# A scratch clear on GpSimd behind each gather, in place of the waits for products

### What is the reference?

```python
e = jnp.stack([tbl_0[ids[:, 0]], ..., tbl_31[ids[:, 31]]], axis=1)      # 512 x 32 x 64
p, q = e[:, ids_x, :], e[:, ids_y, :]                                   # the 496 pairs of fields
pw = jnp.einsum('bpi,pij->bpj', p, w)
z = jnp.einsum('bpj,bpj->bp', pw, q)
h = jnp.concatenate([z, dense_ctx], axis=1)
h = jnp.maximum(h @ W_top1 + b_top1, 0.0)
h = jnp.maximum(h @ W_top2 + b_top2, 0.0)
y = h @ W_top3
```

### What was edited?

Every gather from number 16 on (counted from 0) is followed by a clear of a 128x256 f32 scratch tile on GpSimd, and GpSimd waits for that clear before it goes on. The wait of each gather for a product of the chunk before is gone; the wait for the multiplies, for room in `emb`, stays.

```diff
+PAUSE = 256
+PAUSE_FROM = 16
...
+        pause = sb("pause", [P, PAUSE])
...
+        paused = sem("gpsimd_paused")
...
             pool.wait_ge(s_idx, 16)
+            n = 0
             for c in range(BCH):
                 for x in range(FIELDS):
-                    if c:
-
-                        pool.wait_ge(u_ready, (c - 1) * NU + x + 1)
                     if c >= EC and x == 0:
 
                         pool.wait_ge(mult_done, (c - EC + 1) * NU)
...
                     ).then_inc(s_emb[c * KP + x // 2], 16)
+                    if c * FIELDS + x >= PAUSE_FROM:
+
+                        n += 1
+                        nc.gpsimd.memset(pause[:], 0.0).then_inc(paused, 1)
+                        pool.wait_ge(paused, n)
                     for b in range((c - 1) * NT, c * NT):
```

### What did one profiled run look like?

The page is one execution under the profiler, slowest core; times in us unless marked ns, Lnnn a source line. Parts: engine busy times, 40 slices in busy tenths (PEclk is TensorE's granted clock), DMA queues, the critical chain, the costliest instruction groups (busy, mean ns, idle before and its releaser), DMA issues.

```text
span 219.1 us, 7208 instructions
## 1 busy us (share of the span) xinstructions
PE 196.3 (90%) x2584; PEld 143.5 (65%) x2584; DVE 174.2 (80%) x160; ACT 150.5 (69%) x1146; POOL 150.2 (69%) x186
## 2 busy tenths in 40 slices
PE   0119999499999989999999999999999999999994
PEld 0008655387669749666888666876877866668983
DVE  0003799559999999999998999979989989897901
ACT  2010257099799957998289896599959978999201
POOL 4777777777777777777777777777768718777300
PEclk9999999979999999999999999999999999999999
DMA  5676657574111111111111111111110000000000
GB/s 194 245 236 221 223 194 238 205 289 153 25 27 33 28 28 29 25 33 24 29 30 28 33 27 25 33 24 31 31 24 4 4 0 3 1 1 3 3 0 3
DMA packets 6437, 15.29 MB, mean 70 GB/s; under 512 B 2689, under 2 KB 2945, under 8 KB 5250
## 3 DMA queue, kind: packets, MB, share of 16 engines
q1 hardware_dynamic: 2306, 10.62, 13.4%
q0 software_dynamic: 4096, 4.20, 9.4%
HBM read 14.82 MB, written 0.00 MB: 68 GB/s over the span
## 4 chain that ended last, share of the span: by engine, by line
PE 78%; POOL 12%; issue 4%; DMA 4%; ACT 1%; DVE 0%; DVEq 0%
PE pu L497 25%; PE pu L489 24%; PE pz L514 13%; POOL emb L291 12%; PE pt L521 6%; PE pt L464 4%; PE pt L533 3%; DMA emb<-in_tbl,idx 3%; PE pu L521 1%; PE pt L543 1%; DMA idx<-in_ids 1%; PE pt L475 1%; PE pu L533 0%; ACT eT L310 0%; ACT h L334 0%
## 5 line engine op out<-in xcount | busy, mean ns | idle before, releaser
L291 POOL DMA_INDIRECT emb<-in_tbl,idx x128 | 120.9, 945 | 41.9 <-issue 30.8
L319 ACT ACTIVATE turned<-turned 128x64 f32<-128x64 f32 x544 | 130.2, 245 | 1.5 <-DVE turned L398 1.5
L319 ACT ACTIVATION_READ_ACCUMULATOR turned<-turned 128x1 f32 x544 | 103.7, 191 | 0.0
L398 DVE TENSOR_TENSOR turned<-pu,emb 128x1024 f32<-128x1024 f32 x64 | 76.0, 1217 | 8.0 <-PE pu L489 7.7
L416 DVE TENSOR_TENSOR prod<-pu,eT 128x1024 f32<-128x1024 f32 x48 | 57.1, 1217 | 25.2 <-PE pu L497 25.1
L497 PEld LDWEIGHTS pu<-eT,ws 64*128 64x128 f32 x1024 | 65.1, 198 | 10.7 <-issue 9.7
L497 PE MATMUL pu<-eT,ws 64*128 64x128 f32 x1024 | 69.3, 287 | 0.0
L489 PE MATMUL pu<-ws,eT 64*128 64x512 f32 x256 | 65.5, 612 | 0.0
L310 ACT COPY eT<-pt 128x128 f32<-128x128 f32 (+1 forms) x28 | 11.2, 398 | 42.7 <-PE pt L464 42.7
L277 POOL TENSOR_TENSOR turned<-turned 128x512 f32<-128x512 f32 (+4 forms) x45 | 27.3, 607 | 11.8 <-DVE turned L398 8.9
L514 PE MATMUL pz<-prod,select 128*32 128x128 f32 x1024 | 31.4, 274 | 0.0
(11 more groups left out here) (24 smaller groups left out, 25.6 us busy)
## 6 DMA issues: line engine op xcount, KB each, us to landing
ws<-in_w SPq DMA_DIRECT2D x8, 1024.0 KB, 4.9
emb<-in_tbl,idx POOLq DMA_INDIRECT x128, 2.4
w1s<-in_w SPq DMA_DIRECT2D x1, 1024.0 KB
zT<-in_dense SPq DMA_DIRECT2D x1, 512.0 KB, 3.4
w2s<-in_w SPq DMA_DIRECT2D x1, 512.0 KB
idx<-in_ids SPq DMA_DIRECT2D x1, 64.0 KB, 1.8
identity<-in_ident SPq DMA_DIRECT2D x1, 64.0 KB, 1.8
w3s<-in_w SPq DMA_DIRECT2D x1, 1.0 KB
```

What stands on the lines that cost most here:

```text
L291: nc.gpsimd.indirect_dma_start(out=emb[:, c % EC, x, :], out_offset=None, in_=tables[x], in_offset=bass.IndirectOffsetOnAxis(ap=idx[:, c, ...
L319: i = nc.scalar.activation(t, t, ACT.Copy, accum_out=zB[:, b // NT % 2, b % NT * 16 + v:b % NT * 16 + v + 1])
L398: nc.vector.tensor_tensor(turned[:, b % RB, :, :].rearrange("p (x f) i -> p x (f i)", x=2), u.rearrange("p x s i -> p x (s i)"), e, ALU.mu ...
```

### How fast was the old version?

| | |
|---|---|
| time, median of 3 runs (lowest to highest) | 218.19 us (217.83 to 218.67) |
| the profiled execution: own time, span | 220.9 us, 219.1 us |
| busy: PE, DVE, ACT, POOL | 196.3, 174.2, 150.5, 150.2 us |
| gathers on GpSimd (L291) | 128, mean 945 ns, 120.9 us busy |
| median time from a gather's issue to its landing | 2.4 us |
| granted TensorE clock, mean | 0.992 |

### Faster or slower?

Slower: a run takes 13.6% more time than it did.

| | before | after |
|---|---|---|
| time, median of 10 runs each (lowest to highest) | 218.94 us (217.83 to 220.71) | 248.79 us (246.92 to 249.85) |
| profiled execution: own time, span | 220.9 us, 219.1 us | 248.79 us, 247.0 us |
| granted TensorE clock, mean | 0.992 | 0.938 |

The ratio is 1.136, with a 95% interval of 1.131 to 1.140: the change makes the kernel 29.9 us slower. Between the two profiled executions the difference is 27.9 us; it is the one taken apart here. Executions of the kernel before vary by some 3 us (those recorded beside the experiments took 219.5 us and more at a mean granted clock of 0.991 or 0.992, and 218.3 us or less at 0.999 or 1.00), and the profiled one, at 0.992, lies 2.0 us above the median: hence 27.9 and not 29.9.

A forecast was written before the change was run, and what follows sets the result against it. From 43 us on TensorE was taken as the limit, fed by GpSimd's serial gathers. 111 pauses of about 0.41 us made 45.5 us, less 7.5 us of slack gave 38 us; 218.2 + 38 gave 256 us, range 240 to 273.

The forecast's parts named there:

- removing the waits gives nothing: Ahead of GpSimd's gathers: waits for products hold almost nothing up, idle being issue in 0.3 us pieces; dropping them gives about nothing.
- a pause adds about 0.41 us: On GpSimd between gathers: 0.11 us before the clear plus 0.30 us for it, the next gather still needing its 0.30 us.
- the last gather's data had 7.5 us to spare: Before the change: last gather landed near 165.7 us, TensorE transposed its group at 173.16 us, leaving 7.5 us of slack.
- the work behind the last transpose stays at 46 us: At the kernel's end: TensorE's 46 us of work behind the last group's transpose keeps its length.
- the delay of chunk 0 is contained in the sum: In chunk 0, where TensorE already waited for a gather at 43.27 us: the earlier delay adds nothing to the 38 us.
- GpSimd's row sums end the kernel at much the same time: On GpSimd after the last gather: nine row sums of some 3.6 us each finish at much the same time as the kernel.
- The forecast loss of 38 us: At the kernel's end: 45.5 us from 111 pauses less 7.5 us of slack moves the end by 38 us.
- The way in which the time would have stayed: On GpSimd: clear runs inside the 0.30 us gap ahead of each gather, adding under 0.07 us; 218 us; within 0.5%: chance 0.05.

### Why was the prediction right in kind and too high in size?

The prediction was 256 us, with a range of 240 to 273; measured were 248.79 us. The main cause of the loss is the clears: each lengthens the interval between two gathers on GpSimd by 0.30 us (1.25 to 1.55 us), 111 of them stand ahead of the last gather, and TensorE's last group of fields then waits for that gather instead of having its data some 8.7 us early. With the clears alone, the waits for products kept, the kernel took 248.77 us; with the waits removed alone 218.59 us, beside 219.53 us for the kernel before.

- **That removing the waits gives nothing** held: with the waits removed alone the ratio was 0.998 (0.993 to 1.003). In the profile before, the idle time ahead of nearly every gather was the 0.30 us that gathers without a wait have too, so there was nothing to free.
- **That a pause adds about 0.41 us** was the term that failed; it added 0.30. The length of the clear was about right (0.33 us measured, 0.30 estimated), in part by luck: it was a choice between two rows, 0.10 and 0.74 us, and none priced a clear of that size. Wrong was a gap of 0.11 us ahead of the clear, taken from the additions that follow the last gather: the clear starts as the gather ends, and the next gather needs 0.27 us behind it instead of 0.30. Over 111 pauses this is some 12 us too much.
- **That the last gather's data had 7.5 us to spare** was near. The landing of 2.4 us counts from the start of a gather's issue, not its end, so they had landed by some 164.7 us; and 173.16 us is the first of the group's four transposes, while the fourth, which takes them, began at 173.5. With the whole change the last gather came 34.5 us later and its transpose 25.8: 8.7 us were absorbed. With a clear of 16 columns, 0.10 us a pause, the gather came 12.2 us late and its transpose 3.5 us: 8.7 us again, and the span grew by 3.5 us only.
- **That the work behind the last transpose stays at 46 us** missed 2.1 us. From the fourth transpose of the group on it went from 45.6 to 47.7 us, because TensorE waits 2.97 us for the last gather, and the granted clock in the 4.7 us behind it is 0.57, where it was 1.00 before; 96 sums take 4.75 us instead of 2.83. The Trainium skill's page "TensorE: Matmul & The Clock Gate", section "What's actually happening", says that the default state is throttled and that activity releases the throttle; the trace agrees, with 0.57 in that stretch and 1.00 in the next.
- **That the delay of chunk 0 is contained in the sum** held: with clears only from gather 32 on, the end moved by the 16 missing pauses (4.72 us at the last transpose, 4.4 us in the time), not by the 2.3 us by which chunk 0 got done earlier.
- **That GpSimd's row sums end the kernel at much the same time** held as far as it went, but they do not set the end: the last two each waited 1 us for VectorE, and the last was done 14.3 us before the end, as in the kernel before (204.8 of 219.1 us, 232.7 of 247.0).

The sum as the traces have it: 111 pauses of 0.30 us (33.2), plus 2.1 us from longer gaps ahead of some of the last gathers, less 0.8 us for the wait for a product that the last but one had before, gives 34.5 us; less 8.7 to spare, 25.8; plus 2.1 behind it, 27.9 us, the difference of the spans (219.1 to 247.0 us). The forecast loss of 38 us was 10 us above this sum: 12.3 us too much for the pauses and 1.2 us too little to spare, less 1.3 us for the gaps and the wait and 2.1 us of slower work that it left out, so in part its errors made up for each other. The way in which the time would have stayed, the clear hidden in the gap ahead of each gather, did not come: the gap comes behind the clear, nearly at its old length.

The Trainium skill's "GPSIMD Engine Reference", section "When to use GPSIMD", says that GpSimd's own cores generate the descriptors of the transfers issued through it. The trace is in line with this: 128 gathers occupy the engine for 121.6 us, and a clear stands in line with them; what the engine does in that time it does not show.

### What carries over to other kernels?

Where one engine issues a serial stream of transfers, read its period from the timeline, price an added instruction as its whole duration plus the change of the gaps around it, and count how many stand ahead of the transfer that the end needs last; subtract what that transfer's data had to spare at their consumer, and only that, once. Take the gap from the same kind of neighbours: a gap ahead of one kind of instruction isn't the gap ahead of another. A wait that never held anything up is worth nothing when removed.

### What did the runs show of the hardware?

- A clear on GpSimd over 128 partitions took 0.10 us for one f32 element, 0.125 us for 16 and 0.326 us for 256. It began at the end of the gather ahead (0.00 us between them), where an addition began 0.11 us after a gather.
- In all four traces with clears, the gap ahead of gathers 113, 115 and so on to 127 (counted from 0) is 0.53 instead of 0.27 us, 2.1 us in all; it begins at that gather whether clears start at 16 or at 32 and whether they are of 16 or 256 columns. The two traces without clears do not have it. Its cause was not looked for and stays open.
- After 3 us in which TensorE did next to nothing, the granted clock in its next 5 us was 0.57 with the whole change, 0.55 with the waits for products kept and 0.51 with clears from gather 32 on, and the same 96 sums took 4.75, 4.88 and 5.28 us, against 2.83 us at a granted clock of 1.00; behind a wait of 1.3 us (clears of 16 columns) the clock was 1.00 and the sums took 2.83 us, as before.
